# Fifteen sorted tiles in batches of 3, 4, 4 and 4, where they were batched 4, 4, 4 and 3

### Which function is being tuned?

```python
h = _layernorm(x) * (1 + ca) + sa
x = x + ga * attn(h)                 # projections, conv, then for every position:
    state = clip(state * exp(dt_t * A) + dt_t * B_t * x_t, -10, 10)
    y = einsum('bn,bdn->bd', C_t, state)
...
h = _layernorm(x) * (1 + cb) + sb
probs = softmax(h @ Wg);  topv, topi = top_k(probs, 2)
h1 = _gelu(einsum('td,edf->tef', h, Wu))        # E = 8, D = 128, F = 256
y = einsum('tef,efd->ted', h1, Wd)
moe = einsum('ted,te->td', y, cw)
x = x + gb * (_gelu(h @ W1) @ W2 + moe)
```

### What was edited?

The first batch of a chunk has three tiles and the last has four. A new list `FIRST` gives the first tile of each batch, and the loads of weights and slots and the stores use it in place of `m * PER`. All places in the order of work, all buffers and all semaphores stay; the counts that `SIZES` feeds follow it. The functions on TensorE and ScalarE (`use`, `up`, `gelu`, `keep_slots`, `keep_down`) take their widths from `SIZES[m]`.

```diff
--- before.py
+++ after.py
@@ -47,7 +47,8 @@
 HBUF = 2
 BATCHES, PER = 4, 4
 TILES = (2 * TOK - E) // P + E
-SIZES = [min(PER, TILES - m * PER) for m in range(BATCHES)]
+SIZES = [TILES - PER * (BATCHES - 1)] + [PER] * (BATCHES - 1)
+FIRST = [sum(SIZES[:m]) for m in range(BATCHES)]
 SLOTS = TILES * P
 SHARED = BATCHES
 TAKES = 2
@@ -411,7 +412,7 @@
             def find_experts(q, m):
 
                 return [sp.value_load(expert[0:1, q % 2, s:s + 1], min_val=0, max_val=E - 1)
-                        for s in range(m * PER, m * PER + SIZES[m])]
+                        for s in range(FIRST[m], FIRST[m] + SIZES[m])]
 
             def load_weights(m, q, experts):
 
@@ -421,7 +422,7 @@
                     sp.wait_ge(work_full, work_count(f"down{m - 2}", q + 2))
                 for u in range(SIZES[m]):
                     sp.dma_start(w_batch[:, m % 2, u, :],
-                                 w_ffn[bass.ds(experts[m * PER + u] + 1, 1)].rearrange("o p f -> (o p) f"))\
+                                 w_ffn[bass.ds(experts[FIRST[m] + u] + 1, 1)].rearrange("o p f -> (o p) f"))\
                       .then_inc(w_loaded[m % 2], 16)
 
             def load_slots(m, q):
@@ -431,7 +432,7 @@
                 if m >= 2:
                     sp.wait_ge(work_full, work_count(f"turnx{m - 2}", q + 2))
                 sp.dma_start(xg[:, m % 2, 0:SIZES[m], :],
-                             slots_in[q % 2][m * PER * P:(m * PER + SIZES[m]) * P, :].rearrange("(u p) d -> p u d", p=P))\
+                             slots_in[q % 2][FIRST[m] * P:(FIRST[m] + SIZES[m]) * P, :].rearrange("(u p) d -> p u d", p=P))\
                   .then_inc(xg_loaded[m % 2], 16)
 
             def store_slots(m, q):
@@ -439,7 +440,7 @@
                 sp.wait_ge(work_read, work_count(f"down{m}", down_round(m, q + 2)))
                 if m < 2 and q >= 2:
                     sp.wait_ge(gathered, GATHERS * (q - 1))
-                sp.dma_start(slots_out[q % 2][m * PER * P:(m * PER + SIZES[m]) * P, :].rearrange("(u p) d -> p u d", p=P),
+                sp.dma_start(slots_out[q % 2][FIRST[m] * P:(FIRST[m] + SIZES[m]) * P, :].rearrange("(u p) d -> p u d", p=P),
                              yo[:, m % 2, 0:SIZES[m], :]).then_inc(yo_stored[m % 2], 16)
 
             def store_out(q):
```

### What does the profiler show before the change?

How to read it: one execution, slowest core, us unless ns; L and a number is a source line. 1 busy time by engine, 2 the same in 40 slices (tenths; PEclk the granted TensorE clock), 3 DMA queues, 4 the chain that set the end, 5 groups by cost and what they waited for, 6 DMA issues and landing times.

```text
span 1203.9 us, 36173 instructions
## 1 busy us (share of the span) xinstructions
PE 1126.2 (94%) x13748; PEld 887.3 (74%) x13748; DVE 1006.2 (84%) x2541; ACT 812.0 (67%) x1652; POOL 778.0 (65%) x707
## 2 busy tenths in 40 slices
PE   3598889999999999999999999999999999999997
PEld 1376667868788787868778686878878787878775
DVE  6388889798998889898988889898888989787653
ACT  1784837776776777776777768677677777764442
POOL 2425365678686767678687777868676767735450
PEclk9999999999999999999999999999999999999999
DMA  4000003325153433425144432515344432515500
GB/s 127 19 1 11 2 19 115 114 64 176 39 165 88 139 117 124 121 78 160 52 144 116 131 107 88 171 38 165 88 140 116 126 109 78 164 44 157 167 23 14
DMA packets 129341, 117.83 MB, mean 98 GB/s; under 512 B 13712, under 2 KB 97424, under 8 KB 129168
## 3 DMA queue, kind: packets, MB, share of 16 engines
q1 hardware_dynamic: 120704, 100.14, 27.6%
q0 software_dynamic: 7168, 14.69, 3.9%
q10 hardware_dynamic: 1296, 0.68, 0.3%
HBM read 88.20 MB, written 27.26 MB: 96 GB/s over the span
## 4 chain that ended last, share of the span: by engine, by line
PE 69%; DVE 18%; issue 6%; ACT 3%; POOL 2%; SPq 0%; DVEq 0%; DMA 0%; POOLq 0%; ACTq 0%
PE scan_ps L1463 18%; PE scan_ps L1483 12%; PE y_ps L1502 8%; PE up_ps L1613 8%; PE work L1570 7%; PE work L1509 5%; DVE state L1086 4%; DVE scan_ps L1077 3%; PE scan_ps L1672 3%; DVE h L996 2%; ACT decay L794 2%; PE work L1531 1%; PE scan_ps L1657 1%; PE up_ps L1657 1%; DVE hot L1259 1%
## 5 line engine op out<-in xcount | busy, mean ns | idle before, releaser
L794 ACT ACTIVATE decay<-dt,neg_a 128x256 f32<-128x256 f32 x1024 | 424.9, 497 | 1.0 <-DVE dt L1116 0.5
L1086 DVE TENSOR_SCALAR state<-scan_ps 128x512 f32<-128x512 f32 x512 | 328.8, 683 | 60.3 <-PE scan_ps L1483 57.8
L1077 DVE TENSOR_TENSOR scan_ps<-scan_ps,state 128x512 f32<-128x512 f32 x512 | 331.8, 693 | 54.7 <-PE scan_ps L1463 52.4
L1463 PE MATMUL scan_ps<-ident,decay 128*128 128x128 f32 x2048 | 297.7, 282 | 28.7 <-DVE state L1086 22.9
L1463 PEld LDWEIGHTS scan_ps<-ident,decay 128*128 128x128 f32 x2048 | 223.8, 142 | 88.2 <-DVE state L1086 65.4
L1483 PEld LDWEIGHTS scan_ps<-dtx_tok,b_rows 32*128 32x128 f32 x4096 | 167.3, 186 | 82.1 <-DVE scan_ps L1077 59.6
L1483 PE MATMUL scan_ps<-dtx_tok,b_rows 32*128 32x128 f32 x4096 | 218.6, 296 | 8.9 <-DVE scan_ps L1077 8.8
L1502 PE MATMUL y_ps<-state,c_diag 128*32 128x128 f32 x4096 | 164.9, 279 | 0.0
L611 POOL DMA_INDIRECT slots_in<-h,place x112 | 111.4, 995 | 69.4 <-issue 46.3
L544 POOL TENSOR_TENSOR b_rows<-b_tok,row_mask 128x1024 f32<-128x1024 f32 x64 | 121.4, 1909 | 18.7 <-PE scan_ps L1483 18.7
L562 POOL DMA_INDIRECT yg<-slots_out,place x112 | 108.6, 969 | 38.4 <-issue 32.4
(11 more groups left out here) (191 smaller groups left out, 1510.1 us busy)
## 6 DMA issues: line engine op xcount, KB each, us to landing
w_batch<-in_w_ffn SPq DMA_DIRECT2D x210, 256.0 KB
xg<-slots_in SPq DMA_DIRECT2D x42, 256.0 KB
slots_out<-yo SPq DMA_DIRECT2D x42, 256.0 KB, 3.3
x_in<-in_x SPq DMA_DIRECT2D x64, 64.0 KB, 2.3
x_res<-in_x SPq DMA_DIRECT2D x64, 64.0 KB, 3.2
out_y<-base SPq DMA_DIRECT2D x64, 64.0 KB, 1.8
xg<-slots_in SPq DMA_DIRECT2D x14, 192.0 KB
slots_out<-yo SPq DMA_DIRECT2D x14, 192.0 KB, 2.1
```

The source lines that it names most:

```text
L794: nc.scalar.activation(decay[:, groups, n, :], dt[:, q % 2, tokens].rearrange("p (g b) -> p g b", b=BQ), ACT.Exp, scale=neg_a[:, n:n + 1]) ...
L1077: nc.vector.tensor_tensor(half_of(i), half_of(i), rows_of_state(k + 1, i), ALU.mult).then_inc(decayed, 1)
L1086: nc.vector.tensor_scalar(rows_of_state(k, i), half_of(i), -CLIP, CLIP, ALU.max, ALU.min).then_inc(state_done, 1)
L1463: last = nc.tensor.matmul(scan_ps[:, g // 2, g % 2 * D:(g % 2 + 1) * D], decay[:, at // BQ, :, :].rearrange("p n b -> p (n b)"), ident[:, ...
```

### How fast was the old version?

| | |
|---|---|
| time, median of 3 runs | 1206.65 us (1205.33 to 1206.85) |
| profiled execution, time / span | 1205.61 us / 1203.9 us |
| granted TensorE clock, mean | 0.999 |
| PE busy | 1126.2 us, 94% of the span |
| VectorE busy | 1006.2 us, 84% |
| ScalarE busy | 812.0 us, 67% |
| GpSimd busy | 778.0 us, 65% |
| chain that ended last | PE 69%, VectorE 18%, issue 6%, ScalarE 3% |
| `up_ps` matmuls of the sorted tiles (L1613) | 104.9 us, x840 |
| `work` matmuls down of the sorted tiles (L1570) | 104.4 us, x840 |

### Faster or slower?

The kernel now needs 0.55% more time.

| | before | after |
|---|---|---|
| time, median | 1206.75 us (6 runs, 1205.26 to 1209.26) | 1213.66 us (6 runs, 1212.36 to 1216.74) |
| ratio | 1 | 1.0055, 95% interval 1.0042 to 1.0068 |
| profiled execution, time / span | 1205.61 / 1203.9 us | 1216.74 / 1215.0 us |
| granted TensorE clock, mean | 0.999 | 0.992 |
| PE busy / VectorE busy / GpSimd busy | 1126.2 / 1006.2 / 778.0 us | 1132.4 / 1007.9 / 778.4 us |

The change costs 0.55%, some 6.6 us. The profiled execution is the slowest of the six: its granted clock was 0.83 from 170 to 190 us, at the start of round 2. Rounds are counted from 0.

What follows compares the result with a forecast made beforehand. TensorE was taken as the bound nearly everywhere, except where it waits for VectorE ahead of the decays. The terms summed to +0.25 us a round, +3.5 us over 14 rounds: 1210.0 us, range 1204.5 to 1213.5 in 8 of 10 cases.

Steps and rivals of the forecast that it cites:

- Up in step 8: 0.4 us earlier, kept: Up products of step 8, one tile less: 0.4 us earlier, kept, since TensorE is the bound there.
- Down in step 10: worth nothing: Down products of step 10, one tile less: the 0.4 us saved become a longer TensorE wait for VectorE's h.
- Up in step 13: 0.4 us more, in full: Up products of step 13, one tile more: TensorE takes 0.4 us more, none of it swallowed by a wait.
- Down in step 1: 0.25 us of 0.4 stay: Down products of next round's step 1: 0.4 us more; VectorE's chain through yz lets waiting swallow some 0.15, 0.25 us stay.
- Weight loads should stay hidden: Weight loads for the products: they cost TensorE no wait, with the fourth tile of batch 3 the tightest.
- -0.4 + 0 + 0.4 + 0.25: Per-round terms of step 8 (up), step 10 (down), step 13 (up) and step 1 (down), summing to +0.25 us.

### Why was the prediction right in its direction and short in its size?

The prediction gave 1210.0 us, 3.5 us slower, with a range of 1204.5 to 1213.5 us. Measured was 1213.66 us, ratio 1.0055 (1.0042 to 1.0068), 6.6 us slower: the way was right, the size about half, and the median 0.2 us above the range's end.

**The direction came right by luck.** In the prediction's sum the up products of steps 8 and 13 cancel, and the whole loss is the 0.25 us of step 1 that it let stay. There nothing stayed. The loss came from the other side: the saving of step 8 that the prediction kept was lost.

**The main cause of the slowdown** is that the fourth tile of the last batch stands in step 13, where TensorE has no wait to take it in, while all the time saved in steps 8 and 10 falls ahead of a wait for VectorE in step 11, which is held up by a GpSimd instruction that did not get earlier (h, on VectorE ahead of that wait, took 2.81 us where it took 2.36). In rounds of 68.39 us before and 68.99 us after, step 13 has +0.56 us of the +0.60 us. With only that fourth product of step 13 left out, the round fell to 68.53 us and the ratio to 1.0023 (1.0010 to 1.0036).

**"Up in step 8: 0.4 us earlier, kept" was the step that failed.** Step 8 did get 0.45 us shorter, but step 11 grew by 0.90 us: 0.44 us was step 10's own saving, the rest that of step 8. A product put back into step 8, which costs TensorE 0.45 us, left the round at 68.98 us; that kernel's ratio of 1.0076 (1.0049 to 1.0104) is 0.21% above the changed kernel's, and its trace has 2.6 us more waiting for weights. The prediction looked only at TensorE and VectorE. GpSimd waits for no other engine from the start of step 8 up to its instruction that writes b_rows (1.90 us), and starts this one 12.35 us behind the start of step 8 in both kernels. So b_rows stood later against VectorE's normalisation of h, by 0.42 us in round 8 and by 0.45 us as a median. The first instruction of h stands until b_rows ends, and h took 2.82 us where it took 2.40. That GpSimd alone does this is shown by the kernel before with two tiny GpSimd additions ahead of b_rows: b_rows 0.28 us later, h 0.27 us longer, the round 0.35 us longer, ratio 1.0044 (1.0028 to 1.0061). With b_rows moved away from h altogether, no instruction of h took over 341 ns and step 11 fell by 1.40 us; the kernel was still slower than before (ratio 1.0039, 1.0020 to 1.0058), as the next normalisation on VectorE then stood behind another b_rows tile and step 13 grew by 1.00 us.

The Trainium skill, "SBUF — State Buffer", section "Who interferes with whom", states that the SBUF port pair of VectorE and GpSimd is the only point where engines contend in SBUF, and that it is an exclusive lock rather than shared bandwidth. The traces agree: the blocked instruction ended 0.09 us behind GpSimd's in both kernels, and the other four of the five kept 0.33 us.

**"Down in step 10: worth nothing" was right.** Step 10 got 0.44 us shorter and the wait in step 11 took it all.

**"Up in step 13: 0.4 us more, in full" was right, and 0.16 us short.** The product costs 0.45 us. With it left out another 0.11 us stayed (4.33 us against 4.22). By the timelines that is ScalarE, which no run tested by itself: its copy of four transposed tiles takes 0.60 us instead of 0.49, and a table load and the gelu that frees `up_ps` stand behind it.

**"Down in step 1: 0.25 us of 0.4 stay" was wrong; about 0.01 us stay.** The wait of 0.69 us in step 3 fell to 0.25 us. Leaving this product out of the changed kernel won nothing (ratio 1.0062, 1.0040 to 1.0084; round 68.98 us). VectorE's reading of the transposed y did come 0.29 us later, as the prediction had it within 0.04 us, but an instruction behind it, the comparison `over`, stood 0.28 us less for GpSimd's convolution (0.56 us instead of 0.84, and 0.84 again with the product left out).

**"Weight loads should stay hidden" held but for 1.1 us.** TensorE waited for weights 1.1 us in three rounds, and never before. In the four variants with 3, 4, 4 and 4 tiles it was 0.3 to 3.7 us, and none in the variant with 4, 4, 4 and 3. The prediction had named the fourth tile of batch 3 as the tightest, and the rounds that wait do so in step 13; whether the added tile alone makes the weights late was not tried.

In all, the sum the prediction made, -0.4 + 0 + 0.4 + 0.25, was in truth -0.45 in step 8, +0.46 in steps 10 and 11 together, +0.56 in step 13 and +0.02 in steps 1 to 3, about +0.60 us a round. Over rounds 3 to 13 that is 11 x 0.60 = 6.6 us of the 7.4 us in the traces. The rest stands in rounds 4 and 10, which had late weights (0.2 and 0.4 us), and in round 9 (1.04 us longer instead of 0.60), where TensorE waited 2.10 us in step 11 instead of 1.65 and the granted clock then was 0.50, the 1.2 GHz level, for some 3 us. The same drop stands in round 9 of the kernels with the product of step 13 or of step 1 left out, and in none of the other four traces; whether the change brings it about was not tried.

### What carries over to other kernels?

When TensorE gets a piece of work less, ask which engines get earlier with it and which do not: two engines that shift against each other can meet at a lock that neither's busy share shows. Look at the maximum of a group of instructions beside its median; an instruction of 1.4 us in a group of 0.33 us each, which ends just when another engine's does, is likely a blocked one, and moving the other engine's instruction shows whether it is. And balance batches by the waits of the steps they fall in, not by their number of tiles: the same 0.45 us was free in steps 1, 8 and 10 and cost all of itself in step 13.

### What did the runs show of the hardware?

- A `TENSOR_SCALAR` of VectorE, SBUF to SBUF, of 128 x 128 f32, takes 0.33 us alone and 1.93 us when it starts 0.06 us behind a GpSimd instruction of 1.91 us; it ends 0.08 us behind it.
- VectorE's `TENSOR_TENSOR` with two inputs in SBUF (`over`) also took longer the earlier it started ahead of the end of GpSimd's instruction (0.84 us when 0.52 us ahead, 0.56 us when 0.25 us ahead), while its operations on `scan_ps` in PSUM kept 0.68 to 0.70 us each, all 512 of them, also beside the same GpSimd work.
- Two GpSimd additions of 128 x 12 f32 lasted 0.36 us together and moved the instruction behind them by 0.28 us; that was enough to cost 0.35 us a round.
- Behind a wait of 2.10 us of TensorE the granted clock was 0.50 for some 3 us, and eight f32 transposes of 128 x 128 took 1.97 us instead of 1.25.
